# Second attention: reload of the expert weights in eight pieces behind eight units, instead of one transfer ahead of them

### Which function is being tuned?

```python
# second attention: 16 heads, two maps each, halves of width 8
p1 = softmax(einsum('bthd,bshd->bhts', q1, k1) * scaling)
p2 = softmax(einsum('bthd,bshd->bhts', q2, k2) * scaling)
attn = einsum('bhts,bshe->bthe', p1, v) - lambda_full * einsum('bhts,bshe->bthe', p2, v)
...
# mixture of experts, before and after that attention, 32 experts, 6 per token
h = silu(einsum('ecd,edi->eci', xb, w1)) * einsum('ecd,edi->eci', xb, w3)
ob = einsum('eci,eid->ecd', h, w2)
```

### What does the change do?

The one transfer of 7168 columns (28 KB in each of 128 partitions) ahead of SP's loop is taken out. In its place the first eight turns of the loop each issue a transfer of 896 columns (3.5 KB in each partition) after their stack load and maxima row. The expert stage waits for all eight pieces.

```diff
         SCRATCH = 7168
+        PIECES = 8
...
                     if b + h:
                         parts_stored(1, b, h)
-            sp.dma_start(W13[:, 0:SCRATCH], d["w13"][:, 0:SCRATCH]).then_inc(S["w13_in"], 16)
             for u in range(UNITS - 4):
 
                 sp.wait_ge(S["u1_scores"], 16 * u + 16)
                 load_unit(u + 4)
                 max_rows(u + 2, (u + 2) % 4)
+                if u < PIECES:
+                    q = SCRATCH // PIECES
+                    sp.dma_start(W13[:, u * q:(u + 1) * q], d["w13"][:, u * q:(u + 1) * q]).then_inc(S["w13_in"], 16)
             max_rows(14, 2)
...
-                pe.wait_ge(S["w13_in"], 48 + 16 * n)
+                pe.wait_ge(S["w13_in"], 48 + 16 * PIECES * n)
                 pe.wait_ge(S["s_y"], T * (n + 1))
```

### What does the profiler show before the change?

How to read it: one execution, slowest core, us unless ns; L and a number is a source line. 1 busy time by engine, 2 the same in 40 slices (tenths; PEclk the granted TensorE clock), 3 DMA queues, 4 the chain that set the end, 5 groups by cost and what they waited for, 6 DMA issues and landing times.

```text
span 981.8 us, 13994 instructions
## 1 busy us (share of the span) xinstructions
PE 806.1 (82%) x4057; PEld 474.0 (48%) x4064; DVE 505.1 (51%) x1308; ACT 455.0 (46%) x915; POOL 405.0 (41%) x494
## 2 busy tenths in 40 slices
PE   6865679767799999955696999988975879999991
PEld 4531235545477777742232333232323647777771
DVE  5895897542133323315495888877754123333321
ACT  3256785321134444462464777765762114444440
POOL 0253000077436666661311222211265706666663
PEclk9975999778999999986797999999997989999996
DMA  8937779123567777759846222201032457778766
GB/s 256 294 131 178 193 185 382 47 102 134 160 160 149 149 150 149 149 87 97 153 109 193 44 45 45 44 24 23 1 110 85 142 165 146 150 146 151 150 112 160
DMA packets 107194, 131.30 MB, mean 134 GB/s; under 512 B 19144, under 2 KB 96904, under 8 KB 106120
## 3 DMA queue, kind: packets, MB, share of 16 engines
q1 hardware_dynamic: 84104, 99.69, 37.8%
q0 software_dynamic: 23040, 31.00, 19.3%
HBM read 74.23 MB, written 56.21 MB: 133 GB/s over the span
## 4 chain that ended last, share of the span: by engine, by line
PE 54%; DMA 12%; issue 11%; DVE 11%; ACT 7%; POOL 4%; SPq 2%; POOLq 0%; ACTq 0%; DVEq 0%
PE PS L770 9%; PE PS L795 6%; PE PS L883 6%; PE PS L867 6%; PE PS L941 5%; PE PS L717 4%; DMA y1b<-stack_mem,meta_i 4%; DMA y0b<-stack_mem,meta_i 3%; PE PS L736 3%; PE PS L453 2%; PE PS L758 2%; DMA parts<-W 2%; PE PS L542 2%; PE PS L782 2%; POOL y1a L1894 1%
## 5 line engine op out<-in xcount | busy, mean ns | idle before, releaser
L1356 DVE TENSOR_REDUCE nm<-PS 128x1 f32<-128x512 f32 x256 | 162.1, 683 | 47.5 <-PE PS L867 47.0
L770 PE MATMUL PS<-W,stack_mem 128*128 (+1 forms) x512 | 176.5, 469 | 3.5 <-DVE stack_mem L1307 3.5
L1792 ACT ACTIVATE e_mem<-PS 128x512 f32<-128x512 f32 x256 | 139.4, 599 | 65.9 <-PE PS L941 65.2
L1324 DVE TENSOR_TENSOR e_mem<-e_mem,PS 128x176 f32<-128x176 f32 x128 | 43.2, 338 | 218.6 <-ACT e_mem L1692 189.0
L1878 POOL DMA_INDIRECT xbuf<-W,idx x96 | 94.8, 988 | 91.2 <-issue 83.1
L795 PE MATMUL PS<-stack_mem,e_mem 88*128 88x256 f32 x512 | 121.3, 379 | 2.1 <-ACT e_mem L1672 2.1
L867 PE MATMUL PS<-stack_mem 96*128 96x512 bf16 x256 | 99.4, 396 | 15.9 <-DMA stack_mem<-parts 8.7
L770 PEld LDWEIGHTS PS<-W,stack_mem 128*128 128x128 f32 x512 | 94.0, 194 | 37.1 <-DVE stack_mem L1307 4.7
L1682 ACT ACTIVATE stack_mem<-PS,meta_w 128x256 f32<-128x256 f32 x128 | 53.8, 471 | 117.5 <-PE PS L795 117.5
L941 PE MATMUL PS<-stack_mem 99*128 99x512 bf16 x256 | 97.8, 388 | 10.7 <-DMA stack_mem<-mr 7.8
L795 PEld LDWEIGHTS PS<-stack_mem,e_mem 88*128 88x128 f32 x512 | 92.2, 190 | 13.1 <-ACT e_mem L1672 2.6
(11 more groups left out here) (208 smaller groups left out, 1284.5 us busy)
## 6 DMA issues: line engine op xcount, KB each, us to landing
stack_mem<-xbuf SPq DMA_DIRECT2D x64, 289.0 KB, 3.6
stack_mem<-w_dram SPq DMA_DIRECT2D x64, 176.0 KB
xbuf<-empty SPq DMA_DIRECT2D x2, 4624.0 KB, 27.7
parts<-W SPq DMA_DIRECT2D x64, 128.0 KB
W<-w_dram SPq DMA_DIRECT2D x2, 3584.0 KB, 13.8
W<-w_dram SPq DMA_DIRECT2D x2, 3136.0 KB, 24.1
stack_mem<-parts SPq DMA_DIRECT2D x32, 192.0 KB
stack_mem<-parts SPq DMA_DIRECT2D x64, 96.0 KB
```

The costliest lines, as they stand in the source:

```text
L770: last = mm(PS[:, 2 + 2 * (k % 2) + s, 0:2 * INTER], XBT[k % 2][:, c, s * P:(s + 1) * P], W13[:, bass.ds(e * (C * 2 * INTER) + c * 2 * INT ...
L1324: v.tensor_tensor(GE[k % 2][s], HE[k % 2][s], PS[:, 2 + 2 * (k % 2) + s, INTER:2 * INTER], ALU.mult)\
L1356: v.tensor_reduce(nm[:, w % 2, x // MU, x % MU:x % MU + 1], PS[:, row_bank(z), :], AX_X, ALU.max, negate=True).then_inc(S["u1_maxed"], 1)
L1792: act_fn(E[j % 2][:, m, :], PS[:, y % 3, :], ACT.Exp, scale=SCALE1).then_inc(S["u1_exp"], 1)
```

### How fast was the old version?

| what | before |
| --- | --- |
| time, median of 3 runs | 981.07 us (978.56 to 981.43) |
| profiled execution | 983.58 us, span 981.8 us |
| granted TensorE clock, mean | 0.908 |
| PE busy | 806.1 us (82%) |
| DVE busy | 505.1 us (51%) |
| ACT busy | 455.0 us (46%) |
| POOL busy | 405.0 us (41%) |
| chain that ended last | PE 54%, DMA 12%, issue 11%, DVE 11%, ACT 7% |
| transfers `W<-w_dram` of 3584.0 KB | 2, 13.8 us from issue to landing |

### What was predicted before the run?

The prediction took TensorE's wait for unit 2's maxima row to lie on the chain that ended last. Removing the stall with its slow restart gave 981.07 - 9.9 = 971.2 us, range 968.9 to 973.9.

### What happened to the run time?

Run time went down by 1.0%.

| | before | after |
| --- | --- | --- |
| median of 4 runs | 981.25 us (978.56 to 983.32) | 970.96 us (968.87 to 971.44) |
| ratio after / before | | 0.9895, 95% interval 0.9876 to 0.9914 |
| span of the profiled execution | 981.8 us | 969.6 us |
| mean granted TensorE clock | 0.908 | 0.921 |

The kernel became faster by 10.3 us, about 1%. (A fourth run of the kernel before moved its median from 981.07 to 981.25 us.) The first thing to look at is what answers to the earlier trace rows: the timeline of TensorE in the kernel after, from the AV products of unit 1 (the exponentials of the scores times the values; L886, the first at 510.91 us) to those of unit 2 (523.57 us), and the first score of unit 2 (L944 at 518.90 us).

What follows compares the result with a forecast made beforehand.

Steps and rivals of the forecast that it cites:

- The size: Second attention, AV products around unit 2's wait: 16.03 us against 6.11 us one unit later, so 9.9 us would go.
- The slow restart as part of the gain: TensorE after unit 2's wait: it comes back at half its clock, so the stall costs more than its 7.75 us.
- That the row would come in time without the reload in front: Unit 2's maxima row would land near 521 us, ahead of its need at 522.7 us.
- That the added pieces find room: Loop's queue: eight 448 KB pieces, each following its unit's row, next load 12.7 us after the last; no wait should appear.
- estimate of 1.7 us a piece: Reload pieces in the loop: estimated transfer of each 448 KB piece, 13.8 / 8.
- That order does it: Second attention's queue: taking the reload from in front of unit 2's row removes nearly all of the 9.9 us.
- That the row was late because it stood behind the reload on its queue: Unit 2's row, issued 4 us after the 13.8 us reload on one queue, kept TensorE waiting 7.75 us.
- That later stages move up unchanged: Stages after the stall keep their times: 981.07 - 9.9 = 971.2 us.
- That slower was possible through eight held-up rows, at 985 us: Each piece holds up the next stack load and row, TensorE feels 8 x 1.7 = 13.8 us; slower had chance 0.02.

### Why was the prediction right?

The main cause of the outcome: TensorE waited 7.75 us in unit 2 of the second attention for a 12 KB row of maxima, which was issued 4 us behind a 3584 KB reload of expert weights and landed only 12.0 us after its own issue; it then ran 2.0 us longer at a low granted clock. The change issues the first part of the reload just behind that row, the row lands 2.2 us after its issue, and these 9.9 us are gone. The whole gain was 10.3 us (ratio 0.9895, 0.9876 to 0.9914).

- The size. The forecast took the distance between two groups of AV products (the exponentials of the scores times the values) around the wait and subtracted the same distance one unit later, 9.9 us. The trace after has 9.92 us less between the AV products of units 1 and 2. Subtracting only the listed wait, 7.75 us, would have given 973.3 us and missed the restart. The forecast time of 971.2 us met a median of 970.96 us. That it came within 0.3 us is luck in part: the gain is known to about 2 us to each side.
- The slow restart as part of the gain. The forecast said that TensorE comes back at half its clock. It held: before, the clock was granted at 0.57 in the wait and 0.81 behind it, and scores took 0.61 to 0.63 us there and not 0.38; after the change it was 1.00 in the same stretch. With only half of the reload ahead of the row the wait fell to 2.37 us, and its restart still cost 1.17 us.
- That the row would come in time without the reload in front, about 1.7 us ahead of its need. It held: it landed 1.9 us ahead of its first use, behind its own stack load.
- That the added pieces find room. It held: no row or stack load was waited for in any unit that has a piece. One transfer behind the last row of all, with no piece between the units, gave the same distance between units, 12.67 us against 12.66, and a ratio of 0.9889. The forecast's estimate of 1.7 us a piece was the share of the whole transfer; from issue to landing a piece took 3.4 us, which nothing waited for.
- That order does it. The forecast put the whole gain down to the reload leaving its place in front of the row, and asked of the pieces only that they find room. It held, though nothing had shown it yet. Eight pieces left at the old place kept a wait of 7.56 us and gave a ratio of 1.001; one whole transfer, moved behind the first row, gave 0.9893.
- That the row was late because it stood behind the reload on its queue. This step is only partly right. It did stand behind it, with a stack load in between, but a queue of its own would not have freed it. With the reload sent from ScalarE's queue 1.04 us ahead of the row (2.9 us later in unit 1 than before), and the row on SP's queue as ever, the wait was still 6.43 us and the ratio 0.9964: the DMA engines were 0.96 busy in that wait, and the row's 1 KB packets went through one at a time between 28 KB packets of the reload. It did not change the sum, since the change moves the reload behind the row in both senses. The Trainium skill, DMA: Bandwidth & Descriptors, Rules for kernel authors, says that transfers issued from SP, ACT and GpSimd share the same 16 DMA engines and interleave, so that spreading them gains no bandwidth; this run agrees that they interleave, with 6.43 us of wait for a row on a queue of its own; how much bandwidth was gained it does not show. The same page of the Trainium skill, Queues, rings and completion order, says that an engine goes round between queues packet by packet; the packet records of this run agree, with one 28 KB packet of about 1.1 us between two packets of the row.
- That later stages move up unchanged. Nearly: in the two traces 1.6 us were given back behind the attention, which is within what the traces of the other kernels differ by there.
- That slower was possible through eight held-up rows, at 985 us. It did not come: none of the rows was waited for.

What stays open: on the other queue the first packet of the row moved 4.3 us after the issue and not 1.4 us, more than one 28 KB packet accounts for, and a reload in smaller packets was not tried there. The distances and the ratios of the kernels agree within the intervals, so no other cause of some size is needed; the intervals of the single runs are wide, 2 to 5 us to each side.

### What carries over to other kernels?

A large load that is needed late should be issued right behind the small transfer that is needed soon, not ahead of it; a second queue did not protect the small transfer here (6.43 us of wait). Cutting the load up gained nothing here, at the old place or at the new. It may if the next small transfer comes well before the whole has landed, which no run here shows. To price a wait on TensorE from a profile, take the distance between two like instructions around it and subtract the same distance where nothing waits: the restart at the low clock is then in it. When a reload must be moved, look for the time between two small transfers (here 12.7 us) and compare it with the load's landing (12.0 us): here the whole load just fitted.

### What did the runs show of the hardware?

- A separate queue did not protect a small transfer: with 3584 KB in flight from ScalarE's queue, a 12 KB row on SP's queue landed after 10.6 us (519.95 to 530.52 us), against 2.2 us in the changed kernel; in the wait for it the engines moved 372 GB/s. Its 1 KB packets and the 28 KB packets of the reload took turns, about 1.1 us a turn.
- A wait of 2.37 us was followed by a restart at the low clock, and not at once: the first scores behind it took 0.38 to 0.39 us, later ones up to 0.63 us, and the AV products 1.94 us against 1.06. The wait of 7.75 us cost 2.0 us in this way, that of 2.37 us cost 1.17 us.
